# Attention output product: the division on ScalarE, the bias in the product, the second residual on VectorE; layer norm statistics of the alu stage for all tiles together

### Which function is being tuned?

```python
agg = segment_sum(att[..., None] * V[senders], receivers)      # 3125 x 8 heads x 64
x = x + (agg.reshape(-1, 512) @ Wff + bff)
n = layernorm(x)
# nibbles and marks are read from n: 4 one-hot groups of 16 columns, columns 0:3, 105:107
y_add, y_sub = pipeline(features, Wa, ba), pipeline(features, Ws, bs)     # three small layers
out = n; out[128:144] += 2 * onehot(res_lo); out[144:160] += 2 * onehot(res_hi); out[160] += carry
x = x + out
g = layernorm(x)                                               # input of the graph convolution
```

### What does the change do?

In the attention output stage Pool's two additions are gone. The bias, which was added to the rows of x, is put into the product: a matrix of ones (2 x 125) times a matrix whose two rows are the high and the low part of the bias, a 13th product per tile; the two rows are made once, ahead of the loop. The division goes from VectorE to ScalarE, in eight scalings of 64 columns per tile; the pipeline has one more lag between it and the rest. The addition to x2 goes from Pool to VectorE. In the alu stage the statistics of all 25 tiles are taken first, one root, reciprocal and product serve all of them, and then the even tiles are normalized on VectorE and the odd ones on ScalarE; the stores keep their order.

```diff
--- before.py
+++ after.py
@@ -1203,7 +1203,12 @@
         w = sb("w_ff", [P, KT, D])
         w_hi = sb("w_ff_hi", [P, KT, D], F32R)
         w_lo = sb("w_ff_lo", [P, KT, D], F32R)
-        b = sb("b_ff", [P, D])
+        b = sb("b_ff", [2, D])
+        b_lo = sb("b_ff_lo", [2, D])
+        b_st = sb("b_ff_st", [2, D], F32R)
+        ones = sb("ones4", [2, P], F32R)
+        pair_i = sb("pair_i", [2, 1], I32)
+        pair = sb("pair", [2, 2])
         w16 = sb("w16", [P, 4 * 16])
         w16_i = sb("w16_i", [P, 4 * 16], I32)
         xt = sb("xt4", [P, 2, D])
...
         block = ph.enter_context(nc.Block())
 
         @block.sync
         def _(sp):
             sp.dma_start(w[:], Wff.rearrange("(k p) n -> p k n", p=P)).then_inc(w_in, 16)
-            sp.dma_start(b[:], bff.rearrange("(o n) -> o n", o=1).to_broadcast([P, D])).then_inc(w_in, 16)
+            sp.dma_start(b[:], bff.rearrange("(o n) -> o n", o=1).to_broadcast([2, D])).then_inc(bias_in, 16)
 
             def load(i, s):
                 sp.wait_ge(x1_ready, i + 1)
@@ -1247,25 +1253,13 @@
         @block.gpsimd
         def _(pool):
             nc.gpsimd.iota(w16_i[:], [[0, 4], [-1, 16]], base=16, channel_multiplier=0).then_inc(w16_ready, 1)
-            pool.sem_inc(x2_ready, 2)
-            pool.wait_ge(w_in, 32)
-
-            def add_bias(i, s):
-                pool.wait_ge(x_in[s], lap(i, s))
-                pool.sem_inc(pool_carrier, 1)
-                nc.gpsimd.tensor_tensor(xt[0:T, s, :], xt[0:T, s, :], b[0:T, :], ALU.add).then_inc(xb_ready, 1)
-
-            def second_residual(i, s):
-                pool.wait_ge(chain3, 3 * i + 2)
-                pool.sem_inc(pool_carrier, 1)
-                nc.gpsimd.tensor_tensor(x2[0:T, bass.ds(i * D, D)], x1[0:T, s, :], y[0:T, s, :],
-                                        ALU.add).then_inc(x2_ready, 1)
-
-            over(pool, NT, (0, add_bias), (1, second_residual))
+            nc.gpsimd.iota(pair_i[:], [[0, 1]], base=0, channel_multiplier=1).then_inc(pair_ready, 1)
 
         @block.scalar
         def _(act):
-            act.wait_ge(w_in, 32)
+            act.wait_ge(bias_in, 16)
+            nc.scalar.copy(b_st[:], b[:]).then_inc(bias_hi, 1)
+            act.wait_ge(w_in, 16)
             nc.scalar.copy(w_hi[:], w[:]).then_inc(whi_ready, 1)
             act.wait_ge(deg_sqrt, 1)
             nc.scalar.activation(dis[0:T, :], dis[0:T, :], ACT.Sqrt).then_inc(deg_sqrt, 1)
@@ -1279,7 +1273,15 @@
                 act.wait_ge(var_ready, i + 1)
                 nc.scalar.activation(std[0:T, s, :], mv[0:T, s, 1:2], ACT.Sqrt, bias=eps[0:T, :]).then_inc(std_ready, 1)
 
-            over(act, NT, (0, high), (2, root))
+            def divide(i, s):
+                act.wait_ge(attT_psum, i + 1)
+                for h in range(H):
+                    t = nc.scalar.mul(att[0:T, s, h * DH:(h + 1) * DH], acc[0:T, bass.ds(i * AW + (EH + h * DH), DH)],
+                                      rden[0:T, bass.ds(i, 1), h:h + 1].rearrange("p o h -> p (o h)"))
+                t.then_inc(att_ready, 1)
+
+            act.wait_ge(rden_ready, 1)
+            over(act, NT, (0, divide), (1, high), (3, root))
 
         @block.tensor
         def _(pe):
@@ -1299,17 +1301,20 @@
                     pe.wait_ge(wlo_ready, 1)
                 pe.wait_ge(lo_ready, i + 3)
                 pe.wait_ge(x1_ready, i + 1)
+                nc.tensor.matmul(psM[0:T, s, :], ones[:, 0:T], b_st[:], start=True, stop=False)
                 for k in range(KT):
                     c = slice(k * T, (k + 1) * T)
                     t = product3(nc, psM[0:T, s, :], (attT_hi[:, s, c], attT_lo[:, s, c]),
-                                 (w_hi[:, k, :], w_lo[:, k, :]), k == 0, k == KT - 1)
+                                 (w_hi[:, k, :], w_lo[:, k, :]), False, k == KT - 1)
                 t.then_inc(m_ready, 1)
 
+            pe.wait_ge(bias_ready, 1)
             over(pe, NT, (0, transposes), (1, product))
 
         @block.vector
         def _(dve):
             dve.sem_inc(x1_ready, 2)
+            dve.sem_inc(x2_ready, 2)
             dve.sem_inc(lo_ready, 2)
             c = Chain(dve, chain)
             nc.vector.tensor_scalar(dis[0:T, :], tiles[:, :, 0], 1.0, None, ALU.add).then_inc(deg_sqrt, 1)
@@ -1321,6 +1326,16 @@
             c.link(nc.vector.tensor_tensor(rden[0:T], rden[0:T], none[0:T], ALU.add))
             c.link(nc.vector.reciprocal(rden[0:T], rden[0:T]))
             c.link(nc.vector.tensor_tensor(rden[0:T], rden[0:T], common, ALU.mult))
+            dve.sem_inc(rden_ready, 1)
+            nc.vector.memset(ones[:].bitcast(F32), 1.0)
+            dve.wait_ge(pair_ready, 1)
+            c.link(nc.vector.tensor_copy(pair[:, 0:1], pair_i[:]))
+            dve.wait_ge(bias_hi, 1)
+            c.link(nc.vector.tensor_tensor(b_lo[:], b[:], b_st[:].bitcast(F32), ALU.subtract))
+            c.link(nc.vector.tensor_scalar(pair[:, 1:2], pair[:, 0:1], -1.0, 1.0, ALU.mult, ALU.add))
+            c.link(nc.vector.tensor_scalar(b_lo[:], b_lo[:], pair[:, 0:1], None, ALU.mult))
+            nc.vector.scalar_tensor_tensor(out=b_st[:], in0=b_st[:].bitcast(F32), scalar=pair[:, 1:2], in1=b_lo[:],
+                                           op0=ALU.mult, op1=ALU.add).then_inc(bias_ready, 1)
             dve.wait_ge(w16_ready, 1)
             c.link(nc.vector.tensor_copy(w16[:], w16_i[:]))
             dve.wait_ge(deg_sqrt, 2)
@@ -1329,14 +1344,6 @@
             nc.vector.tensor_tensor(w_lo[:], w[:], w_hi[:].bitcast(F32), ALU.subtract).then_inc(wlo_ready, 1)
             c1, c3 = Chain(dve, chain1, 1), Chain(dve, chain3, 3)
 
-            def divide(i, s):
-                dve.wait_ge(attT_psum, i + 1)
-                nc.vector.tensor_tensor(
-                    att[0:T, s, :].rearrange("p (h d) -> p h d", h=H),
-                    acc[0:T, bass.ds(i * AW + EH, D)].rearrange("p (h d) -> p h d", h=H),
-                    rden[0:T, bass.ds(i, 1), :].rearrange("p o h -> p h o").to_broadcast([T, H, DH]),
-                    ALU.mult).then_inc(att_ready, 1)
-
             def low(i, s):
                 dve.wait_ge(hi_ready, i + 1)
                 nc.vector.tensor_tensor(attT_lo[:, s, :], psT[:, s, 0:KT * T], attT_hi[:, s, :].bitcast(F32),
@@ -1344,7 +1351,7 @@
 
             def residual(i, s):
                 c1.start(i)
-                dve.wait_ge(xb_ready, i + 1)
+                dve.wait_ge(x_in[s], lap(i, s))
                 dve.wait_ge(m_ready, i + 3)
                 dve.wait_ge(x2_ready, i + 1)
                 nc.vector.tensor_tensor(x1[0:T, s, :], psM[0:T, s, :], xt[0:T, s, :], ALU.add).then_inc(x1_ready, 1)
@@ -1369,9 +1376,11 @@
                                         y[0:T, s, 0:3].rearrange("p (f j) -> p f j", f=1), 0.5, None, ALU.is_gt)
                 nc.vector.tensor_copy(opc[0:T, bass.ds(i, 1), :],
                                       y[0:T, s, 105:107].rearrange("p (f j) -> p f j", f=1))
+                nc.vector.tensor_tensor(x2[0:T, bass.ds(i * D, D)], x1[0:T, s, :], y[0:T, s, :],
+                                        ALU.add).then_inc(x2_ready, 1)
                 c3.end()
 
-            over(dve, NT, (0, divide), (1, low), (2, residual), (3, features))
+            over(dve, NT, (1, low), (2, residual), (3, features))
 
 
 GE_PARTS = ((0, 0, P), (1, P, GE - P))
@@ -1696,12 +1705,13 @@
         iota16 = sb("iota16", [P, 16])
         hot = sb("hot", [P, NT, 2, 16])
         carry = sb("carry", [P, NT])
-        stats = sb("stats6", [P, 2, 6])
-        mv = sb("mv6", [P, 2, 2])
-        std = sb("std6", [P, 2, 1])
-        rstd = sb("rstd6", [P, 2, 1])
...
@@ -1711,23 +1721,22 @@
 
         @block.sync
         def _(sp):
-            def store(i, s):
-                sp.wait_ge(g_ready, i + 1)
-                sp.dma_start(g_d[bass.ds(i, 1), :, :].rearrange("o p d -> p (o d)"), acc[:, bass.ds(i * AW, D)]).then_inc(g_out, 16)
-
             sp.wait_ge(x2_ready, 1)
             sp.dma_start(x2_d.rearrange("(t p) d -> p t d", p=T),
                          x2[0:T, :].rearrange("p (t d) -> p t d", d=D)).then_inc(g_out, 16)
-            over(sp, NT, (0, store))
+            for i in range(NT):
+                sp.wait_ge((g_even, g_odd)[i % 2], i // 2 + 1)
+                sp.dma_start(g_d[i], acc[:, i * AW:i * AW + D]).then_inc(g_out, 16)
             sp.wait_ge(g_out, 16 * (NT + 1))
 
         @block.scalar
         def _(act):
-            def root(i, s):
-                act.wait_ge(var_ready, i + 1)
-                nc.scalar.activation(std[0:T, s, :], mv[0:T, s, 1:2], ACT.Sqrt, bias=eps[0:T, :]).then_inc(std_ready, 1)
-
-            over(act, NT, (0, root))
+            act.wait_ge(var_ready, 1)
+            nc.scalar.activation(std[0:T], mv[0:T, :, 1], ACT.Sqrt, bias=eps[0:T, :]).then_inc(std_ready, 1)
+            act.wait_ge(scale_ready, 1)
+            for i in range(1, NT, 2):
+                nc.scalar.activation(acc[0:T, i * AW:i * AW + D], x2[0:T, i * D:(i + 1) * D], ACT.Identity,
```

(52 more changed lines are left out.)

### What does the profiler show before the change?

One profiled execution on the slowest core, in us unless ns is written; L12 is line 12 of the kernel. 1 busy time (PEld: TensorE's weight loads), 2 busy tenths in 40 slices (PEclk: granted clock), 3 DMA queues, 4 the chain that ended last, 5 costly groups with the idle time before them and its releaser, 6 DMA issues. The chain is left out here.

```text
span 4351.3 us, 62063 instructions
## 1 busy us (share of the span) xinstructions
PE 3542.7 (81%) x16587; PEld 2646.8 (61%) x16588; DVE 2615.9 (60%) x5770; ACT 1373.7 (32%) x4268; POOL 546.8 (13%) x542
## 2 busy tenths in 40 slices
PE   0278887676899999999658279989998997799999
PEld 0145554333555555555444158978896887698988
DVE  9777776887899999999795533333333221422321
ACT  0010000554778788788314111111111000321211
POOL 0000000000544444444230000000000000000000
PEclk9999998998999999999889689999998999899999
DMA  3020000133777777777110265575566454310100
GB/s 133 20 91 25 28 26 28 81 155 135 251 246 248 249 246 248 249 247 247 62 37 1 108 208 168 163 260 179 163 207 227 146 155 119 92 37 28 35 31 19
DMA packets 252915, 586.98 MB, mean 135 GB/s; under 512 B 24763, under 2 KB 120334, under 8 KB 251243
## 3 DMA queue, kind: packets, MB, share of 16 engines
q1 hardware_dynamic: 185963, 339.53, 23.8%
q0 software_dynamic: 66816, 245.68, 17.3%
HBM read 471.28 MB, written 113.69 MB: 134 GB/s over the span
## 5 line engine op out<-in xcount | busy, mean ns | idle before, releaser
L1959 PE MATMUL psA<-adj,x_hi 125*128 125x500 f32 (+1 forms) x2100 | 777.5, 370 | 132.9 <-DMA adj<-adj_d 132.3
L1959 PE MATMUL psA<-adj,x_lo 125*128 125x500 f32 (+1 forms) x2100 | 774.3, 369 | 0.0
L961 POOL DMA_INDIRECT t_kv<-kv_d,t_index x464 | 469.4, 1012 | 853.1 <-PE t_psA L1074 435.2
L1074 PE MATMUL t_psA<-t_kv,t_oh 128*125 128x261 f32 x1856 | 461.5, 391 | 63.9 <-DVE acc L1153 50.6
L1959 PEld LDWEIGHTS psA<-adj,x_hi 125*128 125x128 f32 x2100 | 400.2, 191 | 184.4 <-DMA adj<-adj_d 135.5
L1074 PEld LDWEIGHTS t_psA<-t_kv,t_oh 128*125 128x125 f32 x1856 | 331.7, 187 | 240.9 <-issue 94.0
L1002 ACT ACTIVATE t_kv<-t_kv 128x64 f32<-128x64 f32 x1856 | 466.7, 333 | 5.8 <-issue 5.8
L1057 PE MATMUL t_psQ<-q,t_ohT 125*128 x928 | 447.3, 604 | 0.1
L1959 PEld LDWEIGHTS psA<-adj,x_lo 125*128 125x128 f32 x2100 | 400.6, 191 | 46.3
L2053 DVE TENSOR_TENSOR z_lo<-psA,z_hi 128x500 fp32r<-128x500 f32 (+1 forms) x84 | 46.4, 615 | 605.1 <-ACT z_hi L2007 605.1
L1100 DVE TENSOR_TENSOR t_kv<-t_psQ,t_kv 128x1024 f32<-128x1024 f32 x232 | 288.5, 1244 | 44.1 <-PE t_psQ L1057 43.3
(11 more groups left out here) (431 smaller groups left out, 6741.9 us busy)
## 6 DMA issues: line engine op xcount, KB each, us to landing
adj<-adj_d SPq DMA_DIRECT2D x300, 250.0 KB, 2.7
adj<-adj_d SPq DMA_DIRECT2D x225, 188.0 KB, 2.4
adj_d<-slab SPq DMA_DIRECT2D x4, 6250.0 KB, 17.2
adj_d<-slab SPq DMA_DIRECT2D x3, 4700.0 KB, 15.8
member<-key_d SPq DMA_DIRECT2D x8, 1664.0 KB, 19.6
hi_d<-st_hi SPq DMA_DIRECT2D x50, 256.0 KB
lo_d<-st_lo SPq DMA_DIRECT2D x50, 256.0 KB
x_hi<-hi_d SPq DMA_DIRECT2D x10, 1280.0 KB, 9.1
```

The source lines that it names most:

```text
L961: nc.gpsimd.indirect_dma_start(kv[:, 2 * (u % U) + h, :], None, kv_d, bass.IndirectOffsetOnAxis(ap=index[:, u // MAC % 2, col:col + 1], ax ...
L1074: t = nc.tensor.matmul(psA[0:T, a, 0:AH], oh[:, u % U, h, :], kv[:, 2 * (u % U) + h, D + a * AH:D + (a + 1) * AH], start=(h == 0), stop=(h ...
L1959: t = nc.tensor.matmul(psA[:, f, 0:w], xs[k][0:T, s, f * P:(f + 1) * P], ring[0:T, n % AR, 0:w], start=(s == 0 and k == 0), stop=(s == NT ...
```

### How long did it take before?

| what | us |
|---|---|
| median of three runs | 4359.1 (4358.8 to 4362.69) |
| the profiled execution | 4353.0, span 4351.3 |
| attention output stage: starts of its first instruction, of w_ff_lo, of the nibble stage's part | 2105.2, 2116.01, about 2278 |
| starts of two divisions of successive tiles (VectorE) | 2147.02, 2153.24 |
| busy in 2150 to 2160: VectorE, TensorE, ScalarE, Pool | 9.25, 6.10, 1.33, 4.36 |
| starts of two products in succession, granted clock full | 2150.68, 2150.91 |
| the same, clock at its low level | 2162.97, 2163.40 |
| four transposes of a tile, full clock, low clock | 0.65, 1.09 |
| a table load of ScalarE (L1271) | 1.28 |
| alu stage: first instruction, start of the store of x2, end of VectorE's work, start of the next stage's loads | 2429.4, 2436.54, 2485.9, 2506.97 |

### Faster or slower?

Change in run time: -0.99%.

The kernel after takes 4315.7 us (median of four, 4307.8 to 4322.4) against 4360.9 us for the kernel before on the same chip: ratio 0.9901, 95% interval 0.9887 to 0.9915, so about 43 us less (the two medians are 45 us apart).

What follows compares the result with a forecast made beforehand. VectorE was taken to bound the attention output stage at 6.2 us per tile, falling to 4.5: 25 tiles x 1.7 = 42 us, less about 4, 38 us saved, nothing from the alu stage. Forecast 4321 us, range 4309 to 4333.

Steps and rivals of the forecast that it cites:

- VectorE sets the pace, and Pool's sums stretch it: Attention output loop: VectorE limits at 6.2 us per tile; Pool's sums lengthen its three-column comparison (1.02 us) and division (1.76 us).
- 0.94 us for an undisturbed division: Attention output loop: VectorE's division takes 0.94 us in the few cases where Pool doesn't add the bias, otherwise 1.76.
- 4.3 us for a tile: Attention output, VectorE: 6.2 us less division (1.77) and Pool's hold on the comparison (about 0.85), plus second residual (0.68).
- ScalarE doesn't bind: Attention output: eight scalings take ScalarE 2.0 us per tile, 2.9 us with its copy and root, so it isn't the limit.
- The milder miss: Attention output: a ScalarE table load of 1.28 us around each root would give 5.5 us per tile, 4340 us.
- TensorE's own work at 3.9 us per tile: Attention output: four transposes and 13 products 0.23 us apart need about 3.9 us per tile at full clock.
- 4.5 us per tile instead of 4.3: Attention output: low-clock stretches, products 0.43 us apart, cost some of TensorE's small slack, so 4.5 us per tile was taken.
- The fear on the other side: Attention output: TensorE stays at low clock throughout, 6.7 us per tile, 12 us more in all, 4371 us; slower had chance 0.02.
- the 38 us forecast for the stage: Attention output: 25 tiles x 1.7 = 42 us, less about 4 us, gives a gain of 38 us.
- The 4 us taken off for the longer pipeline: Attention output: about 4 us of the gain lost to the longer pipeline and the bias's preparation, mostly hidden behind the weights' load.
- The alu stage gives nothing: Alu stage: g's stores queue behind x2's big store, so VectorE's roughly 20 us saved become waiting; otherwise up to 20 us gained.

### Why was the prediction right?

**The main cause.** The kernel is faster because the loop of the attention output stage went from 6.2 to 4.35 us per tile; the stage takes 131.6 us instead of 173.9, and these 42 us are the gain of 43. VectorE set the pace there, and two things left it at once: the division, and what Pool's two sums per tile (of the bias and the rows of x, and of the two terms of x2) did to it. Either one taken away alone gave part of it: 4338.8 us with the division alone on ScalarE and 4327.3 us with Pool's sums alone gone, both against 4355.1. The alu stage, the other half of the change, gave nothing (77.6 and 77.9 us).

**VectorE sets the pace, and Pool's sums stretch it.** Right, and shown. With Pool's sums alone taken away, the division fell from 1.76 to 0.68 us and the three-column comparison from 1.03 to 0.16 us, and the kernel took 4327.3 us instead of 4355.1. The prediction had 0.94 us for an undisturbed division; that mean of four held one of 1.75 us that ran beside Pool. The sum for the whole change doesn't use it. By the Trainium skill, GPSIMD Engine Reference, Specifications, Pool shares its SBUF interfaces with VectorE and contends with instructions of two SBUF inputs or in a two-port mode. The traces agree: the division has two SBUF inputs and was stretched; the split of the transposed rows reads one input from PSUM, and with the division alone on ScalarE, where Pool's bias sum ran beside it, it took 0.67 us, as it did without Pool.

**The parts don't add.** The prediction took the division and Pool's delay off VectorE's 6.2 us and added the residual to x2, which gave 4.3 us for a tile; with both parts together it was 4.35. Alone, the division moved to ScalarE saved 20 us of the stage and not 25 x 1.77 = 44: VectorE then waited 0.75 us per tile for Pool, as each tile's features released Pool's sum to x2, behind which, in Pool's order, stood the bias sum that the next residual needs. That circle takes 5.38 us. Pool's sums alone taken away saved 29 us of the stage. 20 + 29 is more than the 42 of both: per tile, 1.08 us of the division's 1.76 was Pool's doing and stands in both savings, and the wait of 0.75 us in the circle lowers the first saving alone; 25 x (1.08 - 0.75) = 8 us, close to the 7 us that are too much.

**ScalarE doesn't bind.** Right: eight scalings take 2.02 us, and ScalarE is busy 5.6 to 7.0 of 10 us. The milder miss that the prediction named, a table load of ScalarE around each square root, didn't come: the only one of the stage stands ahead of the loop.

**TensorE and its clock.** The prediction put TensorE's own work at 3.9 us per tile at full clock. Its terms, 0.65 us of transposes and 13 products 0.23 us apart, add up to 3.6; the trace after has 3.9, as the first two gaps of a tile's products are 0.42 and 0.33 us. On top it allowed 4.5 us per tile instead of 4.3, in case the clock fell now and then as before. This was the one term that was too large: the clock was granted in full from 2140 to 2230, with TensorE busy 9 of 10 us, and the loop ran at 4.35. 25 x 0.15 = 4 us are the difference between the 38 us forecast for the stage and the 42 measured, and most of that between 4321 and 4315.7. The fear on the other side, TensorE at its low level through the stage and 6.7 us per tile, did not come; only the first tile's products ran so, 0.43 us apart.

**The 4 us taken off for the longer pipeline.** Right in size by luck. The prediction took about 4 us off 25 tiles' saving for it and for the preparation of the bias, and 25 x (6.22 - 4.35) = 46.8 is indeed 4.5 more than the 42.3 that the stage gave. But the start cost nothing: the first residual begins 20.7 us into the stage, where before it was 22.4. Nor did the end: 7.5 us from the last residual to the next stage, where before it was 7.9. What is short lies in the loop before, where not all of the 24 gaps between residuals were 6.2 us: the first was 3.2 and the last two 5.2, 5 us less in all.

**The alu stage gives nothing.** Right, and shown: with the new alu stage alone in the kernel before, it took 4354.8 us against 4355.1, the ratio was 0.9999 (0.9989 to 1.0009), though VectorE and ScalarE were done some 23 us earlier. The reason is the store of x2, 6250 KB from 125 partitions, which runs at 127 GB/s with a third of the DMA capacity busy, while the 25 stores of g wait behind most of it. Cut into 112 and 13 partitions its bytes left at about 335 GB/s for the first 17 us; in the kernel after, the alu stage fell from 77.9 to 52.0 us and the time to 4287.1 us, 28 us less. In the kernel before, the same cut gave 4339.3 us against 4355.9 and a stage of 59.8 us, so with the store spread the new order of the alu stage is worth 7.8 us. By the Trainium skill, DMA: Bandwidth & Descriptors, on why a DMA increments its semaphore by 16, a transfer issued so runs on the largest number of engines up to 16 that divides its outermost size: 5 for 125 and 16 for 112. The trace agrees in the share: 5 of 16 is 0.31, and 0.33 was busy. That the g stores stand behind it was argued from the flow; no run put them ahead of it or on another queue.

### What carries over to other kernels?

Before moving work off the busiest engine, look at whether its instructions are as long as their work: a comparison of three columns that takes 1.03 us is probably held up, and the engine whose instruction ends at the same instant is the first suspect; a run without that engine's work settles it (0.16 us here). When two helpers touch one loop, price both parts alone and together, since a second circle may close (here 5.38 us) as soon as the first is opened. And when a stage ends in stores, read the DMA's busy share beside its rate: a third busy at a flat rate points to a transfer on few engines, and here making the computation in front of its end shorter bought nothing until it was spread.

### What did the runs show of the hardware that was not expected?

**The clock.** In the loop before, TensorE was busy 5 to 8 of 10 us, with the granted clock at 0.83 to 0.95 in ten of 14 stretches of 10 us; with Pool's sums gone alone it was busy 8.1 of 10 us, and after 9 of 10 us, both at 1.00 from 2140 to 2230. That is not simply a matter of more work: with the division alone on ScalarE, a tile's products came every 5.4 us instead of every 6.2, and the clock stood at 0.83 to 0.85 in seven of the ten stretches from 2140 to 2240. The stretch of 2200 to 2210 in that run, then in the one with Pool's sums gone (busy of TensorE, its weight loads, VectorE, ScalarE, Pool; granted clock; DMA):

```profile
2200.00:2210.00 10.00, 7.76 (x31) 5.75 (x30) 7.72 (x20) 5.56 (x20) 5.02 (x4) 0.83 0.16 51
2200.00:2210.00 10.00, 8.08 (x34) 5.47 (x34) 9.22 (x25) 1.74 (x4) 0.00 (x0) 1.00 0.16 52
```

Why the clock differs between the two stays open. In the loop before, TensorE stood idle for 2.5 us ahead of most tiles' transposes, after for about 0.5 us ahead of its first product. The falls cost nothing before: the residuals stood 6.2 us apart through them.

**Pool beside VectorE.** The comparison of three columns was not slowed in proportion, it was held until Pool's addition ended. In the kernel before:

```profile
2263.46 1.30 POOL L1261 TENSOR_TENSOR q<-x,y 125x512 f32 x1 [3.67 <-DVE bits L1363]
...
2263.63 1.15 DVE L1368 TENSOR_SCALAR marks<-y 125x3 f32<-125x3 f32 x1
...
2268.67 1.27 POOL L1261 TENSOR_TENSOR q<-x,y 125x512 f32 x1 [2.67 <-DVE bits L1363]
...
2268.83 1.13 DVE L1368 TENSOR_SCALAR marks<-y 125x3 f32<-125x3 f32 x1
```

Started 0.16 or 0.17 us behind Pool it takes 1.13 to 1.15 us, and started 0.27 us behind it 1.02; each time it ends within 0.02 us of Pool's addition.

The scaling of a 512-column row costs ScalarE 0.80 us by the mean of its twelve (8.57 us in all, 0.71 apart) and VectorE 0.54 (6.01 us for thirteen, 0.46 apart), so an even split of the tiles leaves VectorE idle for the last 2.7 us.
